# A first tile whose picks reach the gathers in four parts, with the next tile's graph heads between them

**Profile.** The page is one execution under the profiler, slowest core; times in us unless marked ns, Lnnn a source line. Parts: engine busy times, 40 slices in busy tenths (PEclk is TensorE's granted clock), DMA queues, the critical chain, the costliest instruction groups (busy, mean ns, idle before and its releaser), DMA issues.

```text
span 3036.7 us, 41551 instructions
## 1 busy us (share of the span) xinstructions
PE 2076.8 (68%) x13498; PEld 1365.3 (45%) x13498; DVE 1620.0 (53%) x6394; ACT 1055.9 (35%) x2091; POOL 1981.9 (65%) x2075
## 2 busy tenths in 40 slices
PE   6266565657565757677686868687878867574888
PEld 4144343334343535445353546454555645353443
DVE  3737554636454655546464646465565646235741
ACT  4033232323232423333242434253434423232632
POOL 0077777777777777777777777777777777774000
PEclk8578776768797878889797979798988979897899
DMA  2033434343434444443434343434334343453310
GB/s 62 16 111 110 142 112 138 114 140 112 137 115 139 115 123 128 126 128 115 139 112 141 113 140 112 138 111 140 112 110 124 104 128 112 128 167 112 115 38 7
DMA packets 172568, 348.17 MB, mean 115 GB/s; under 512 B 38816, under 2 KB 93760, under 8 KB 170176
## 3 DMA queue, kind: packets, MB, share of 16 engines
q0 software_dynamic: 98304, 268.57, 30.6%
q1 hardware_dynamic: 71408, 71.71, 7.5%
q10 hardware_dynamic: 2640, 5.24, 0.5%
HBM read 333.83 MB, written 11.53 MB: 114 GB/s over the span
## 4 chain that ended last, share of the span: by engine, by line
POOL 49%; PE 18%; issue 17%; DVE 9%; ACT 4%; DMA 1%; DVEq 1%; SPq 0%; ACTq 0%; POOLq 0%
POOL ring L757 49%; PE acc L836 4%; PE wide L962 2%; PE turn L827 2%; PE acc L425 2%; DMA ring<-in_kv_table,idxT 1%; DVE kv L1353 1%; PE wide L458 1%; PE wide L465 1%; PE rowsum L808 1%; ACT att_p L1124 1%; ACT att_p L1188 1%; ACT pt_sb L1069 1%; PE acc L877 1%; PE turn L419 1%
## 5 line engine op out<-in xcount | busy, mean ns | idle before, releaser
L757 POOL DMA_INDIRECT ring<-in_kv_table,idxT x2048 | 1974.4, 964 | 791.8 <-issue 614.4
L808 PE MATMUL rowsum<-ring,w_block 128*32 128x256 f32 x4096 | 363.3, 452 | 511.5 <-DMA ring<-in_kv_table,idxT 508.0
L836 PE MATMUL acc<-kv,pt_sb 128*128 128x128 f32 x3968 | 562.7, 292 | 74.3 <-ACT pt_sb L1069 74.1
L836 PEld LDWEIGHTS acc<-kv,pt_sb 128*128 128x128 f32 x3968 | 508.7, 202 | 119.8 <-ACT pt_sb L1069 119.6
L808 PEld LDWEIGHTS rowsum<-ring,w_block 128*32 128x32 f32 x4096 | 98.5, 117 | 735.3 <-DMA ring<-in_kv_table,idxT 576.0
L1069 ACT ACTIVATE pt_sb<-turn 128x512 f32<-128x512 f32 (+3 forms) x544 | 292.0, 559 | 342.6 <-PE turn L827 342.2
L962 PE MATMUL wide<-kv,qT 128*128 128x512 f32 (+3 forms) x576 | 261.4, 588 | 93.9 <-DVE gs L1353 79.1
L1353 DVE CUSTOM_DVE_ANT_0 kv<-wide,att_p 128x2048 f32<-128x2048 f32 x56 | 128.3, 2292 | 210.3 <-ACT att_p L1124 210.1
L1076 ACT ACTIVATE sums_sb<-rowsum 128x256 f32<-128x256 f32 x128 | 48.9, 382 | 507.0 <-PE rowsum L808 506.9
L962 PEld LDWEIGHTS wide<-kv,qT 128*128 128x128 f32 x576 | 110.2, 208 | 219.8 <-issue 219.8
L827 PE MATMUL turn<-ident,kv 128*128 128x128 f32 x1024 | 181.2, 321 | 26.9 <-ACT kv L1086 17.2
(11 more groups left out here) (260 smaller groups left out, 3081.5 us busy)
## 6 DMA issues: line engine op xcount, KB each, us to landing
ring<-in_kv_table,idxT POOLq DMA_INDIRECT x2048
kv<-in_adj SPq DMA_DIRECT2D x27, 1024.0 KB, 5.2
wq_pair<-in_Wq SPq DMA_DIRECT2D x64, 128.0 KB
v_dram<-sums_sb SPq DMA_DIRECT2D x128, 64.0 KB
kv<-v_dram SPq DMA_DIRECT2D x16, 512.0 KB
att_p<-in_Wo SPq DMA_DIRECT2D x16, 512.0 KB, 5.4
kv<-in_adj ACTq DMA_DIRECT2D x5, 1024.0 KB, 7.4
x_dram<-x SPq DMA_DIRECT2D x17, 64.0 KB
```

The costliest lines, as they stand in the source:

```text
L757: pool.indirect_dma_start(ring[:, slot, i, :], None, kv_table, bass.IndirectOffsetOnAxis(idxT[:, r % 2, u:u + 1], 0))\
L808: mm = pe.matmul(rowsum[32 * k:32 * k + 32, 0:ROW], w_block[:, at:at + 32], ring[:, slot, k, :], start=(tk == 0), stop=(tk == 3))
L836: mm = pe.matmul(dst, pt_sb[:, q % 2, b * P:(b + 1) * P], rhs(4 * q + b), start=(q + b == 0), stop=(q == len(widths) - 1 and b == widths[q ...
```

**Timings so far.**

| | us |
|---|---|
| median of 3 runs | 3039.73 (3038.67 to 3040.29) |
| the profiled execution | 3038.43, span 3036.7 |
| GpSimd busy | 1981.9 (65% of the span) |
| TensorE matmuls busy | 2076.8 (68%) |
| VectorE busy | 1620.0 (53%) |
| ScalarE busy | 1055.9 (35%) |
| chain of waits: the gathers on GpSimd | 49% of the span |
| chain of waits: "issue" (no wait that the profile shows) | 17% |

**Computes.**

```python
x = x + L0_gnn(layernorm(x), adj)       # 4 graph heads, softmax over the edges of adj
x = x + L0_ffn(layernorm(x))            # causal attention over looked-up keys and values
x = x + L1_gnn(layernorm(x), adj)
x = x + L1_ffn(layernorm(x))            # 32 experts, one for each row
```

```python
scores, idx = top_k(sim, 16)            # two sides, 128 product keys each
final_scores, pk_idx = top_k(score, 16) # 16 of the 256 pairs
k = sum(softmax(final_scores) * keys_table[ind])    # 16 rows for each input row and head
v = sum(softmax(final_scores) * values_table[ind])
attn = softmax(causal(q @ k.T)); out = (attn @ v) @ Wo
```

**Modification.** Tile 0's picks go to GpSimd in four parts, one for each step. A new item, `first`, holds these four steps and tile 1's four graph heads between them, in a fixed order on each engine. Each step turns its 32 columns of indices and weights with eight small matmuls, and ScalarE copies them out (`first_idx`); GpSimd waits for this semaphore ahead of every eighth quad of tile 0. Since the columns of a part are two heads for all rows, and not all heads for 16 rows, the sums of tile 0 are stored in another order, and its values come back with eight loads in place of one.

A read of the ring is now one quad, and the numbers in the plan are counts of quads. Most tiles keep their places with twice the number; tiles 10 to 14 get other places, two of them new, between the two heads' attention sums and behind them. In steps without attention, the output of the graph head stands behind `pick_pairs` on VectorE.

```diff
                 pending.clear()
-            item["fetch"].append(count["pair"] if wanted else None)
-            if wanted:
-                count["pair"] += 1
-                if count["pair"] % 2 == 0:
-                    pending.append(count["pair"] // 2 - 1)
+            item["fetch"].append(list(range(count["quad"], count["quad"] + wanted)))
+            for _ in range(wanted):
+                count["quad"] += 1
+                if count["quad"] % 4 == 0:
+                    pending.append(count["quad"] // 4 - 1)
         assert len(pending) <= 2
         items.append(item)
-    def graph(g, fetch):
-        add("graph", fetch, (1, 3), g=g)
+    def graph(g, kind, fetch, turn_at, end):
+        add(kind, fetch, turn_at, g=g)
         count["heads"] += 4
-        add("end", [0, 0, 0], (1,), g=g, k=None, hide=g + 1, last=False)
+        add("end", end, (1,), g=g, k=None, hide=g + 1, last=False)
     def step(fetch, g=None, k=None, q=None, s=0, end=(0, 0, 0), close=True):
+        fetch = list(fetch) + [0] * (5 - len(fetch))
         add("step", fetch, (1, 2), g=g, k=k, q=q, s=s)
         count["heads"] += g is not None
...
         add("own", fetch, (0, 1), d=d, g=g)
-    graph(0, [0, 0, 0, 0, 0])
+    graph(0, "graph", [0, 0, 0, 0, 0], (1, 3), [0, 0, 0])
+    graph(1, "first", [1, 1, 2, 1, 3, 2], (), [1, 1, 0])
     for s in range(4):
-        step([0, 0, 0], k=s)
-    graph(1, [1, 1, 1, 1, 1])
-    for s in range(4):
-        left = step([1, 0, 1], g=8 + s, k=4 + s, q=0, s=s, end=[1, 1, 1] if s == 3 else (0, 0, 0))
+        left = step([1, 1, 1 + s % 2], g=8 + s, k=4 + s, q=0, s=s, end=[2, 2, 2] if s == 3 else (0, 0, 0))
     g = 12
     for n in range(1, tiles):
-        own(n - 1, [1, 1], left)
-        counts = [[1, 0, 1], [1, 1, 1], [1, 1, 1], [1, 1, 1]]
+        if 9 < n < tiles - 1:
+            own_counts, end_counts, counts = [1, 1], [1, 0, 1], [[1, 1, 2, 2, 1]] * 4
+        else:
+            own_counts, end_counts, counts = [2, 2], [2, 2, 2], [[2, 0, 2], [2, 2, 2], [2, 2, 2], [2, 2, 2]]
+        own(n - 1, own_counts, left)
         for s in range(4):
             k = 4 * (n + 1) + s
             left = step(counts[s], g=g if g < 4 * tiles else None, k=k if k < 4 * tiles else None, q=n, s=s,
-                        end=[1, 1, 1] if s == 3 else (0, 0, 0))
+                        end=end_counts if s == 3 else (0, 0, 0))
             g += 1
-        assert count["pair"] == 16 * (n + 1)
+        assert count["quad"] == 32 * (n + 1)
     own(tiles - 1, [0, 0], left)
     for it, after in zip(items, items[1:]):
...
     def parts_before(n, h):
         return parts_to[n] + h * len(parts(n))
+    def wait_picks(eng, r, s):
+        if r == 0:
+            eng.wait_ge(first_idx, s + 1)
+        else:
+            eng.wait_ge(idx_ready, r)
     def met(n, h):
...
             pool.tensor_copy(iota32[:, :], iota_i[:, 0:E]).then_inc(c_ident, 1)
             for r in range(T):
-                pool.wait_ge(idx_ready, r + 1)
                 for quad in range(4 * GROUPS):
+                    if quad == 0 or r == 0 and quad % 8 == 0:
+                        wait_picks(pool, r, quad // 8)
                     at = 4 * GROUPS * r + quad
                     slot = at % SLOTS
...
             pe.wait_ge(c_d3_sb, 1)
-            def sum_pair(pair):
-
-                G = pair // 2
-                if pair % 2 == 0:
+            def sum_quad(quad):
+                G, tk = quad // 4, quad % 4
+                if tk == 0:
                     pe.wait_ge(wblock_ready, G + 1)
                     after(pe, rows_copied, G)
-                for i in range(2):
-                    quad = 2 * pair + i
-                    slot = quad % SLOTS
-                    tk = quad % 4
-                    pe.wait_ge(row_in[slot], 64 * (quad // SLOTS + 1))
-                    for k in range(4):
-                        at = (G % 2) * WB + tk * P + k * 32
-                        mm = pe.matmul(rowsum[32 * k:32 * k + 32, 0:ROW],
-                                       w_block[:, at:at + 32], ring[:, slot, k, :], start=(tk == 0), stop=(tk == 3))
-                    mm.then_inc(rows_used, 1)
+                slot = quad % SLOTS
+                pe.wait_ge(row_in[slot], 64 * (quad // SLOTS + 1))
+                for k in range(4):
+                    at = (G % 2) * WB + tk * P + k * 32
+                    mm = pe.matmul(rowsum[32 * k:32 * k + 32, 0:ROW],
+                                   w_block[:, at:at + 32], ring[:, slot, k, :], start=(tk == 0), stop=(tk == 3))
...
                         show_halves(first + 3)
+            def first_sims(s):
+                pe.matmul(turn[1][:, :], xn1T[:, 0, :], mix_keys[:, s * 512:(s + 1) * 512],
+                          start=True, stop=True).then_inc(sims_made, 1)
+            def first_turn(s):
+                pe.wait_ge(first_codes, s + 1)
+                for q in range(4):
+                    cols = slice(32 * s, 32 * s + 32)
+                    pe.matmul(turn[1][32 * q:32 * q + 32, 0:32], w_tile[:, cols], ident[:, 32 * q:32 * q + 32],
+                              start=True, stop=True)
+                    mm = pe.matmul(turn[1][32 * q:32 * q + 32, 32:64], code_tile[:, cols], ident[:, 32 * q:32 * q + 32],
+                                   start=True, stop=True)
+                mm.then_inc(first_turned, 1)
+            def first_picks(it):
+                m = STEPS * it["g"]
+                quads = it["fetch"]
+                pe.wait_ge(xn1T_in, 1)
+                first_sims(0)
+                show_halves(m)
+                pe.wait_ge(sims_in, 1)
+                first_sims(1)
+                pe.wait_ge(sims_in, 2)
+                first_turn(0)
+                show_halves(m + 1)
+                pe.wait_ge(first_idx, 1)
+                sum_head(m, fast_dst[0])
+                fetch(quads[0])
+                first_sims(2)
+                fetch(quads[1])
+                show_halves(m + 2)
+                pe.wait_ge(sims_in, 3)
+                sum_head(m + 1, fast_dst[1])
+                fetch(quads[2])
+                first_turn(1)
+                show_halves(m + 3)
+                pe.wait_ge(first_idx, 2)
+                first_sims(3)
+                fetch(quads[3])
+                pe.wait_ge(sims_in, 4)
+                sum_head(m + 2, fast_dst[2])
+                fetch(quads[4])
+                first_turn(2)
+                pe.wait_ge(first_idx, 3)
+                sum_head(m + 3, fast_dst[3])
+                fetch(quads[5])
+                first_turn(3)
+                pe.wait_ge(first_idx, 4)
             def step(it):
                 m, p, q, s = it["g"], it["k"], it["q"], it["s"]
...
                         pe.wait_ge(gat_out, m + 1)
                     values_of(2 * s)
+                    fetch(pairs[3])
                     pe.wait_ge(p_made, parts_before(q, 2 * s + 2))
                     values_of(2 * s + 1).then_inc(o_made, 1)
+                    fetch(pairs[4])
                 if it["ahead"] is not None:
                     show_head(it["ahead"])
...
                 g, k = it["g"], it["k"]
                 if k is not None:
-                    pe.wait_ge(codes_ready, k + 1)
+                    pe.wait_ge(codes_ready, k)
                     after(pe, rows_out, it["kept"])
                     pe.transpose(turn[1][:, 0:P], w_tile[:, :], ident[:, :])
                     pe.transpose(turn[1][:, P:2 * P], code_tile[:, :], ident[:, :]).then_inc(codes_turned, 1)
@@ -1017,7 +1092,7 @@
                     show_scores(0, T - 4, 1)
                 fetch(it["fetch"][0])
                 if k is not None:
-                    pe.wait_ge(idx_ready, k + 1)
+                    pe.wait_ge(idx_ready, k)
                 turn_groups(it["turn"][1])
                 fetch(it["fetch"][1])
...
                         act.wait_ge(hide_ready, T)
-                    act.activation(kv[:, r, 0:H * P].rearrange("p (h t) -> p t h", h=H)[:, 16 * q:16 * q + 16, :],
-                                   turn[1][:, 0:P].rearrange("p (u h) -> p u h", h=H), ACT.Copy).then_inc(rows_out, 1)
-
-            def fetch(pair):
-                if pair is not None and pair % 2 == 1:
-                    copy_group(pair // 2)
+                    if r == 0:
+                        act.activation(
+                            kv[:, 0, (q // 2) * 2 * P:(q // 2 + 1) * 2 * P]
+                            .rearrange("p (e a b u) -> p b u a e", e=2, a=4, b=2)[:, q % 2],
+                            turn[1][:, 0:P].rearrange("p (u a e) -> p u a e", a=4, e=2), ACT.Copy).then_inc(rows_out, 1)
...
                         exp_head(first + s + 2, fast_dst[s + 2])
+            def first_picks(it):
+                m = STEPS * it["g"]
+                quads = it["fetch"]
+                def take_sims(s):
+                    act.wait_ge(sims_made, s + 1)
+                    after(act, picks_done, s)
```

(161 more changed lines are left out.)

**Outcome.** The edit saved 1.6% of the run time.

The changed kernel took 2990.86 us (median of 4, 2989.75 to 2997.26) against 3039.31 us before: a ratio of 0.9838, 95% interval 0.9823 to 0.9854, so 1.6% faster. The same kernel run again beside the experiments gave 2992.13 us and a ratio of 0.9841 (0.9824 to 0.9857).

The account below looks back on a forecast made before the run. The prediction took the stream of 2,048 gathers on GpSimd to set the end. From 3039.7 us it took off 41 for the earlier start and 8 in tiles 10 to 14, giving 2991 us, range 2979 to 3004.

Parts of the forecast that it names:

- The main step: Start of GpSimd's gather stream: tile 0's first gather needs only pick step 0, so the stream starts 41 us earlier.
- Near 117 us: Tile 0's first gather: about 2.3 us for matmuls and copies after step 0 ends at 114.63 us, before 157.82.
- The remaining picks stay ahead: Tile 0's later hand-overs: one 14 us step and a graph head fit into each 40 us of gathers.
- The way to the other side: Hand-overs wait behind graph heads and ring reads, the stream runs dry, about 3051 us; chance of slower 0.03.
- No new gap there: Tile 1's picks: they follow the ring reads, which also move forward, so no new gap was expected; no size.
- About 8 us back: Tiles 10 to 14: reads as single quads spread over the step were to give back about 8 us.
- the distance to the early rate: Late-stretch gathers before the change: 251 took 327 us, 1.303 each, 12 us above the early rate of 1.254.

Follow-up runs that it names:

- the second profile: The changed kernel run once more with no edit, for another profile: median 2992.13 us, ratio 0.9841; the profiled execution took 2993.32 us.

**Why the prediction was right.**

The forecast was 2991 us from a gather stream that starts 41 us earlier, plus 8 us given back in tiles 10 to 14, and the kernel took 2990.86 us. The main step held; two smaller ones were off and nearly cancelled.

**The main cause is the earlier start of the gathers.** They bound the kernel from their first to their last: 2,048 gathers, each followed by the next after 0.30 us unless the ring was full. Before the change, 30 gaps were put down to a full ring, 25.9 us in all, some 17 us more than 30 usual gaps. The start of the gathers moved from 157.8 to 117.2 us, the start of the last one from 2770.3 to 2725.3 us in the second profile, and the work behind the last stayed at 264 us. With the hand-over in four parts alone, and the reads of the late tiles at their old places, the kernel took 2997.66 and, again, 2997.55 us, against 3040 and 3042 us before; with the new places alone it took 3038.95 us beside 3040.01. With the first gather held back by 18.4 us in the changed kernel, the time rose by 14.5 us.

**"Near 117 us" for the first gather**: 117.28, with two misses that nearly cancelled. Tile 0's first pick step took its 13.7 us, but began at 102.0 us and not at 100.9. From its end to the first gather, the turn and the copies took 1.5 us and not 2.3; no run shows 2.3 us, and the nearest row before, the hand-over of the whole tile, took 1.95 us (155.87 to 157.82). When that step begins differs between executions, 100.3 to 104.5 us in the profiles, and the change does not touch it. What the change does touch is the same in all: from the step's start to the first gather 56.9 us in both profiles with all picks at once, 15.3 us in all five with four parts and no delay put in. That is 41.7 us, for the 41 forecast.

**"The remaining picks stay ahead"**: they did, by a wide margin. The last part of tile 0's picks was ready at 174.2 us, 65 us before its first gather, and tile 1's picks at 259.8, 20.4 us before theirs. The way to the other side, a stream run dry behind the graph heads at about 3051 us, needed hand-overs that come later than one for each 40 us of gathers; the first three to follow took 57 us together.

**"No new gap there"**: right, but a term was left out. In the kernel before, tile 0's gathers already met short waits for a slot, of 2.66, 1.24 and 0.75 us. The steps that ran beside them read four quads each, which are gathered in 20.1 us, but took 22.9, 20.6 and 20.4 us (VectorE's graph logits start at 226.59, 249.44, 270.08 and 290.44 us): the gathers caught up with the reads. In the changed kernel these steps hold three or four quads, and VectorE picks the pairs before it turns to the graph head's output: tile 0's gathers took 163.7 us in place of 166.9. With that order put back alone they took 164.8 us, with one wait of 1.52 us, so it carries about a third of the gain; what the rest hangs on was not tried alone. These 3 to 4 us were not in the forecast.

**"About 8 us back" in tiles 10 to 14 was too much.** In the traces this stretch went from 821.4 to 818.3 us, 3 us; with the hand-over kept and the old places it took 823.3 and 819.5 us. By time the new places were worth 1 us without the hand-over, within the uncertainty of none, and some 3 to 5.5 us beside it. Taking the distance to the early rate (12 us in 327 us) as waits was near the mark: five waits for a slot there come to 9.8 us beyond the usual gap. The step that failed is the next one, that single quads spread over the step would take most of these waits away. They removed the waits where these stood, three of the five in tile 13 (the first three rows below, from the kernel before), and put another at the 33rd gather of each of tiles 10 to 13, the longest again in tile 13 (the single row, from the changed kernel's second profile):

```profile
2336.17 0.94 POOL L757 DMA_INDIRECT ring<-in_kv_table,idxT  x1 [3.71 <-PE rowsum L808]
2369.51 0.94 POOL L757 DMA_INDIRECT ring<-in_kv_table,idxT  x1 [3.21 <-PE rowsum L808]
2401.03 0.94 POOL L757 DMA_INDIRECT ring<-in_kv_table,idxT  x1 [1.64 <-PE rowsum L808]
```

```profile
2273.74 0.95 POOL L783 DMA_INDIRECT ring<-in_kv_table,idxT  x1 [4.93 <-PE rowsum L831]
```

This gather waits for the read at the third place of the tile's first step. TensorE came to it at 2272.80 us, 9.8 us behind the one quad at the second place (2262.99), while a quad is gathered in 5.0 us. In tiles 10 to 14 the waits beyond the usual gap came to 13.2 us before the change, and to 13.4 and 11.3 us in the two profiles of the changed kernel. Over all profiles they were 11.4 to 16.7 us with the old places and 9.2 to 13.4 with the new ones, 2.8 us less in the mean: that is most of the 3 us.

**Tile 15 gave 2.6 us back**, 171.6 us after 169.0. GpSimd's gathers are 0.8 us longer in sum there (131.06 after 130.30 us), and the remaining 1.8 us are one wait of 2.12 us for a slot at the 49th gather; this was not foreseen either. It does not stand in every execution: the tile took 169.0 us, without such a wait, with the first gather held back, and 168.8 us with VectorE's old order in the steps of tile 1's picks.

The sum by the traces is thus 40.6 + 3.2 + 3.1 + 0.7 + 0.4 - 2.6 = 45.4 us of span where 49 were forecast. The medians differ by 48.5. The rest is within what executions of one kernel differ by: eight of the changed one lay between 2989.75 and 2997.26 us. So that the median came within 0.2 us of the forecast is chance; that most of the gain comes from the earlier start is not.

**What to carry to other kernels.**

Where one engine issues work back to back from its first instruction to its last, look first at when it may start: here a hand-over in quarters brought its start forward by 40 us, and nearly all of that reached the end, while moving reads about inside the stream brought about 3 us. Hand over the smallest part that lets the stream begin, then compare the time for which each part feeds it (40 us) with the time to the next one. Ask also what the stages beside the stream waited for before, since a reordering that aims at the start can take away waits there. Where reads are moved to remove a wait, look at the longest distance between two places of the new order: here it made a wait of its own.

**What the runs showed of the hardware.**

A gather takes GpSimd 0.95 us in the median, but 2.0 to 2.2 us at the end of the stream, while VectorE runs long operations whose operands are all in SBUF. The end of the changed kernel's second profile, first GpSimd, then VectorE in the same stretch:

```profile
2707.61 0.95 POOL L783 DMA_INDIRECT ring<-in_kv_table,idxT  x1 [0.30 <-issue]
2708.86 1.53 POOL L783 DMA_INDIRECT ring<-in_kv_table,idxT  x1 [0.30 <-PE rowsum L831]
2710.70 2.23 POOL L783 DMA_INDIRECT ring<-in_kv_table,idxT  x1 [0.30 <-issue]
2713.23 2.02 POOL L783 DMA_INDIRECT ring<-in_kv_table,idxT  x1 [0.30 <-issue]
2715.55 2.23 POOL L783 DMA_INDIRECT ring<-in_kv_table,idxT  x1 [0.30 <-issue]
```

```profile
2709.05 1.23 DVE L1805 TENSOR_SCALAR kv<-kv 128x2048 bf16<-128x2048 f32 x1 [3.74 <-ACT mix_keys L1358]
2710.35 1.76 DVE L1808 TENSOR_TENSOR kv<-kv,mix_keys 128x1536 f32<-128x1536 f32 x1
2712.22 1.76 DVE L1811 CUSTOM_DVE_ANT_0 kv<-kv 128x1536 f32<-128x1536 f32 x1
```

The gather beside the first of these operations took 1.53 us, each of the seven behind it 2.0 to 2.23, and the next gather waits for nothing that the profile shows beyond its usual 0.30. The last eight together took about 9 us more than at 0.95; in the kernel before six took 2.0 us or more, and the last eight had an excess of 8.6 us. The length of VectorE's operation alone does not do it: its graph logits, 2.29 us each with one input in PSUM (`wide`) and one in SBUF, left all 151 gathers that overlapped them in the second profile at 0.94 to 0.95 us. The runs show that the two coincide; none took VectorE's operations away, so that the one causes the other is not shown here.

The Trainium skill, in "SBUF — State Buffer", section "Who interferes with whom", says that "A DVE instruction with two SBUF inputs contends with a GpSimd instruction that reads SBUF", and that beside VectorE in a two-port mode whoever issues first gets the shared port pair for the whole instruction. The trace agrees with the first: 0.95 us became 2.0 to 2.23 beside operations of 1.76 us with two SBUF inputs (L1808 and L1811). Whether the operation of 1.23 us (L1805) ran in a two-port mode no run here shows.
